# Dynamic filter: nine taps of a position side by side in SBUF, and ScalarE's chunk work on five tiles

**Profile.** The page is one execution under the profiler, slowest core; times in us unless marked ns, Lnnn a source line. Parts: engine busy times, 40 slices in busy tenths (PEclk is TensorE's granted clock), DMA queues, the critical chain, the costliest instruction groups (busy, mean ns, idle before and its releaser), DMA issues. The chain is left out here.

```text
span 21043.1 us, 315281 instructions
## 1 busy us (share of the span) xinstructions
PE 17608.9 (84%) x107478; PEld 12840.6 (61%) x107478; DVE 15597.5 (74%) x13587; ACT 11882.1 (56%) x14272; POOL 9704.4 (46%) x8332
## 2 busy tenths in 40 slices
PE   1777768888887888888888888888888889999998
PEld 0333337777776666666666666666666679973333
DVE  7888864444446999999999999999999932224444
ACT  1777765455554555555555555555555532237776
POOL 0555541111113666666666666666666610002222
PEclk9999989999998898998888898888888989999999
DMA  7444433333332111111111111111111135544444
GB/s 277 159 158 160 157 128 81 79 81 79 77 81 46 31 31 29 29 29 29 29 29 30 32 30 29 29 29 29 29 29 30 31 109 149 151 159 184 181 185 169
DMA packets 986354, 1796.95 MB, mean 85 GB/s; under 512 B 47889, under 2 KB 837009, under 8 KB 878674
## 3 DMA queue, kind: packets, MB, share of 16 engines
q1 hardware_dynamic: 528722, 1109.94, 17.4%
q10 hardware_dynamic: 456704, 674.29, 10.7%
HBM read 970.85 MB, written 813.21 MB: 85 GB/s over the span
## 5 line engine op out<-in xcount | busy, mean ns | idle before, releaser
L1016 PE MATMUL df_ps_logit<-df_hidden,df_filter_w 65*128 (+1 forms) x28800 | 4889.1, 328 | 945.1 <-ACT df_terms L1063 813.2
L1016 PEld LDWEIGHTS df_ps_logit<-df_hidden,df_filter_w 65*128 65x128 f32 x28800 | 4445.3, 202 | 1441.8 <-issue 1438.2
L1190 DVE TENSOR_REDUCE df_sums<-df_terms 128x1512 f32 (+1 forms) x1600 | 4834.3, 3021 | 0.0
L1063 ACT ACTIVATE df_terms<-df_ps_logit 128x1512 f32<-128x1512 f32 x1600 | 2290.6, 1432 | 4002.8 <-PE df_ps_logit L1026 3960.5
L1126 POOL TENSOR_TENSOR df_partial<-df_products 128x672 f32<-128x672 f32 x1600 | 2592.9, 1621 | 2785.7 <-DVE df_products L1186 2781.4
L1007 PE MATMUL df_ps_conv<-df_plane,df_conv_w 128*64 128x168 f32 x28800 | 2815.4, 347 | 59.9 <-DMA df_plane<-polar_scratch 56.9
L1186 DVE TENSOR_TENSOR df_products<-df_terms,df_ps_window 128x1512 f32<-128x1512 f32 x1600 | 2755.8, 1722 | 146.2 <-ACT df_ps_window L1069 97.0
L1172 DVE TENSOR_REDUCE df_largest<-df_ps_logit 128x168 bf16<-128x1512 f32 x1600 | 2760.6, 1725 | 82.3 <-PE df_ps_logit L1016 77.3
L1007 PEld LDWEIGHTS df_ps_conv<-df_plane,df_conv_w 128*64 128x64 f32 x28800 | 2177.6, 156 | 1007.1 <-issue 888.9
L832 DVE COPY fs_mirrored<-fs_by_col 128x256 f32<-128x256 f32 x1024 | 719.0, 748 | 2026.9 <-ACT fs_by_col L744 2025.3
L1460 POOL TENSOR_TENSOR ff_x<-ff_y,ff_x 128x512 f32<-128x512 f32 x512 | 644.8, 1270 | 3369.8 <-DMA ff_x<-image_scratch 1838.3
(11 more groups left out here) (171 smaller groups left out, 29501.8 us busy)
## 6 DMA issues: line engine op xcount, KB each, us to landing
df_plane<-polar_scratch SPq DMA_DIRECT2D x320, 486.0 KB, 6.0
filtered_scratch<-df_turned SPq DMA_DIRECT2D x320, 420.0 KB, 4.5
st_x<-in_x SPq DMA_DIRECT2D x64, 2048.0 KB, 7.3
sc_x<-in_x SPq DMA_DIRECT2D x128, 1024.0 KB, 4.8
y_scratch<-sc_y ACTq DMA_DIRECT2D x128, 1024.0 KB, 3.9
xn_scratch<-sc_xn ACTq DMA_DIRECT2D x128, 1024.0 KB, 3.9
fs_x<-xn_scratch SPq DMA_DIRECT2D x256, 512.0 KB, 4.6
image_scratch<-is_image ACTq DMA_DIRECT2D x256, 512.0 KB, 3.5
```

What stands on the lines that cost most here:

```text
L1016: ins = pe.matmul(ps_logit[t][:, tap // 3, tap % 3 * TILE:tap % 3 * TILE + TILE], filter_w[:, tap, :], hidden[:, bass.ds(n % 2 * CHUNK + a ...
L1063: act.activation(terms[t][:, :, :].rearrange("p (b c) q -> p b (c q)", b=3), logits(t), ACT.Exp).then_inc(exped, 1)
L1190: dve.tensor_reduce(sums[:, 0, bass.ds(n % 2 * CHUNK + at(it, t), TILE)], w[:, :, :].rearrange("p k q -> p q k"), AX.X, ALU.add).then_inc( ...
```

**Old kernel.**

- median of three runs: 21034.83 us
- profiled execution, its own time: 21044.92 us
- span in its trace: 21043.1 us
- busy in the span: TensorE, VectorE, ScalarE, GpSimd: 84%, 74%, 56%, 46%
- the filter's first and last product chain (VectorE): from 6.6 ms to 17.0 ms

**Task.**

```python
mag, phase = abs(fft) + 1e-8, angle(fft)
h = gelu(conv2d(concat([mag, phase], 1), fgn1_w, fgn1_b, 'SAME', groups=C))
filters = conv2d(h, fgn2_w, fgn2_b, 'VALID')          # C * 9 * 2 maps
mag_f, phase_f = split(filters, 2, axis=1)
mag_f = softmax(mag_f.reshape(B, C, 9, Hf, Wf), axis=2)
phase_f = softmax(phase_f.reshape(B, C, 9, Hf, Wf), axis=2)
fm = sum(unfold_k(mag) * mag_f, axis=2)               # nine shifted copies
fp = sum(unfold_k(phase) * phase_f, axis=2)
fc = complex(fm * cos(fp), fm * sin(fp))
```

**Change tried.**

`terms` and `products` become [128, 168, 9]: the nine taps of a position lie side by side. The exponential reads PSUM position by position (inner step 168 words, runs of three, banks apart) and writes straight on. The sum on VectorE reads straight on. The product takes the window in the same order. `partial` becomes [128, 168, 4], and GpSimd's four additions read and write rows of 4, of 2 and of 1 element. ScalarE's logarithm and inverse are cut into halves of 840: one after tile 1, three pieces after tile 2; the copy comes after tile 6, |phase| after tile 7, the sine after tile 8. GpSimd's multiplications with the inverted sums come after tiles 3 and 4, and both with the sine and cosine after tile 9. VectorE's clamp comes after tile 5.

```diff
--- before.py
+++ after.py
@@ -891,9 +891,9 @@
 
         sums = m.sb("df_sums", [P, 2, 2 * CHUNK])
         turned = m.sb("df_turned", [P, CHUNK])
-        terms = [m.sb(f"df_terms{t}", [P, TAPS, TILE]) for t in range(2)]
-        products = [m.sb(f"df_products{t}", [P, TAPS, TILE]) for t in range(2)]
-        partial = m.sb("df_partial", [P, 4, TILE])
+        terms = [m.sb(f"df_terms{t}", [P, TILE, TAPS]) for t in range(2)]
+        products = [m.sb(f"df_products{t}", [P, TILE, TAPS]) for t in range(2)]
+        partial = m.sb("df_partial", [P, TILE, 4])
         largest = [m.sb(f"df_largest{t}", [P, TILE], BF16) for t in range(2)]
         group_of = m.sb("df_group_of", [P, C])
         conv_taps = m.sb("df_conv_taps", [P, TAPS])
@@ -921,7 +921,7 @@
 
         tile_of = lambda n, it, t: n * TILES + it * 2 + t
         at = lambda it, t: it * (2 * TILE) + t * TILE
-        logits = lambda t: ps_logit[t][:, :, 0:T3]
+        by_position = lambda t: ps_logit[t][:, :, 0:T3].rearrange("p b (c q) -> p q b c", q=TILE)
 
         def schedule(eng, tile_step, between, after):
 
@@ -1060,7 +1060,7 @@
                     T = tile_of(n, it, t)
                     act.wait_ge(weight_summed, T + 1)
                     act.wait_ge(shifted, T + 1)
-                    act.activation(terms[t][:, :, :].rearrange("p (b c) q -> p b (c q)", b=3), logits(t),
+                    act.activation(terms[t][:, :, :].rearrange("p q (b c) -> p q b c", b=3), by_position(t),
                                    ACT.Exp).then_inc(exped, 1)
 
                     act.wait_ge(multiplied, T + 1)
@@ -1073,21 +1073,33 @@
 
                 def between(n, tile):
                     base = n % 2 * CHUNK
+                    half = CHUNK // 2
+                    w_half = lambda h: sums[:, 0, bass.ds(base + h * half, half)]
+
+                    def logarithm(h):
+                        act.activation(w_half(h), w_half(h), ACT.Ln).then_inc(log_taken, 1)
+
+                    def invert(h):
+                        act.wait_ge(log_taken, n * 2 + (h + 1))
+                        act.sem_inc(log_seen, 1)
+                        act.activation(w_half(h), w_half(h), ACT.Exp, scale=-1.0).then_inc(inverted, 1)
+
                     if tile == 1:
-
-                        w = sums[:, 0, bass.ds(base, CHUNK)]
                         act.wait_ge(weight_summed, n * TILES + (TILES + 2))
-                        act.activation(w, w, ACT.Ln).then_inc(log_taken, 1)
-                        act.wait_ge(log_taken, n + 1)
                         act.sem_inc(log_seen, 1)
-                        act.activation(w, w, ACT.Exp, scale=-1.0).then_inc(inverted, 1)
-                    elif tile == 5:
-
+                        logarithm(0)
+                    elif tile == 2:
+                        logarithm(1)
+                        invert(0)
+                        invert(1)
+                    elif tile == 6:
                         act.wait_ge(filtered, n + 1)
-                        act.activation(turned[0:C, :], turned[C:P, :], ACT.Abs).then_inc(quarter_step, 1)
+                        act.sem_inc(log_seen, 1)
                         act.activation(sums[C:P, 1, bass.ds(base, CHUNK)], sums[0:C, 1, bass.ds(base, CHUNK)],
                                        ACT.Copy).then_inc(trig_done, 1)
                     elif tile == 7:
+                        act.activation(turned[0:C, :], turned[C:P, :], ACT.Abs).then_inc(quarter_step, 1)
+                    elif tile == 8:
 
                         act.wait_ge(quarter_step, n + 1)
                         act.activation(turned[:, :], turned[:, :], ACT.Sin, bias=quarter[:, 0:1],
@@ -1123,32 +1135,33 @@
                     p = products[t]
                     pool.wait_ge(multiplied, T + 2)
                     pool.wait_ge(sum_done, T + 2)
-                    pool.tensor_tensor(partial[:, :, :], p[:, 0:4, :], p[:, 4:8, :], ALU.add).then_inc(sum_step, 1)
+                    pool.tensor_tensor(partial[:, :, :], p[:, :, 0:4], p[:, :, 4:8], ALU.add).then_inc(sum_step, 1)
                     pool.wait_ge(sum_step, T * 3 + 1)
-                    pool.tensor_tensor(partial[:, 0:2, :], partial[:, 0:2, :], partial[:, 2:4, :], ALU.add).then_inc(sum_step, 1)
+                    pool.tensor_tensor(partial[:, :, 0:2], partial[:, :, 0:2], partial[:, :, 2:4], ALU.add).then_inc(sum_step, 1)
                     pool.wait_ge(sum_step, T * 3 + 2)
-                    pool.tensor_tensor(partial[:, 0, :], partial[:, 0, :], partial[:, 1, :], ALU.add).then_inc(sum_step, 1)
+                    pool.tensor_tensor(partial[:, :, 0], partial[:, :, 0], partial[:, :, 1], ALU.add).then_inc(sum_step, 1)
                     pool.wait_ge(result_done, n)
                     pool.wait_ge(sum_step, T * 3 + 3)
-                    pool.tensor_tensor(sums[:, 1, bass.ds(n % 2 * CHUNK + at(it, t), TILE)], partial[:, 0, :],
-                                       p[:, 8, :], ALU.add).then_inc(sum_done, 1)
+                    pool.tensor_tensor(sums[:, 1, bass.ds(n % 2 * CHUNK + at(it, t), TILE)], partial[:, :, 0],
+                                       p[:, :, 8], ALU.add).then_inc(sum_done, 1)
 
                 def between(n, tile):
                     base = n % 2 * CHUNK
                     half = CHUNK // 2
                     first, second = (sums[:, 1, bass.ds(base + h * half, half)] for h in range(2))
-                    if tile == 2:
-                        pool.wait_ge(inverted, n + 1)
+                    if tile == 3:
+                        pool.wait_ge(inverted, n * 2 + 1)
                         pool.wait_ge(sum_done, n * TILES + (TILES + 2))
                         pool.sem_inc(inverse_seen, 1)
-                        pool.tensor_tensor(first, first, sums[:, 0, bass.ds(base, half)], ALU.mult)
-                    elif tile == 3:
+                        pool.tensor_tensor(first, first, sums[:, 0, bass.ds(base, half)], ALU.mult).then_inc(divided, 1)
+                    elif tile == 4:
+                        pool.wait_ge(inverted, n * 2 + 2)
+                        pool.sem_inc(inverse_seen, 1)
                         pool.tensor_tensor(second, second, sums[:, 0, bass.ds(base + half, half)], ALU.mult).then_inc(divided, 1)
-                    elif tile == 8:
+                    elif tile == 9:
                         pool.wait_ge(trig_done, n * 2 + 2)
                         pool.sem_inc(trig_seen, 1)
                         pool.tensor_tensor(turned[:, 0:half], turned[:, 0:half], first, ALU.mult)
-                    elif tile == 9:
                         pool.tensor_tensor(turned[:, half:], turned[:, half:], second, ALU.mult).then_inc(result_done, 1)
 
                 schedule(pool, tile_step, between, nothing)
@@ -1169,7 +1182,7 @@
 
                 def find_max(T, t):
                     dve.wait_ge(logit_mm, T + 1)
-                    dve.tensor_reduce(largest[t][:, :], logits(t).rearrange("p b (c q) -> p q b c", q=TILE),
+                    dve.tensor_reduce(largest[t][:, :], by_position(t),
                                       AX.XY, ALU.max).then_inc(max_done, 1)
 
                 def tile_step(n, slot, it, t, steps_left):
@@ -1178,22 +1191,22 @@
                         find_max(T + 1, 1 - t)
                     first = ps_window[:, 0:TILE]
                     window = bass.AP(tensor=first.tensor, offset=first.offset,
-                                     ap=[list(first.ap[0]), [EDGE, 3], [1, 3], [1, TILE]])
+                                     ap=[list(first.ap[0]), [1, TILE], [EDGE, 3], [1, 3]])
                     w = terms[t]
                     dve.wait_ge(exped, T + 3)
                     dve.wait_ge(windowed, T + 1)
                     dve.wait_ge(sum_done, T + 1)
-                    dve.tensor_tensor(products[t][:, :, :].rearrange("p (a b) q -> p a b q", a=3),
-                                      w[:, :, :].rearrange("p (a b) q -> p a b q", a=3), window,
+                    dve.tensor_tensor(products[t][:, :, :].rearrange("p q (a b) -> p q a b", a=3),
+                                      w[:, :, :].rearrange("p q (a b) -> p q a b", a=3), window,
                                       ALU.mult).then_inc(multiplied, 1)
                     dve.wait_ge(result_done, n)
                     dve.tensor_reduce(sums[:, 0, bass.ds(n % 2 * CHUNK + at(it, t), TILE)],
-                                      w[:, :, :].rearrange("p k q -> p q k"), AX.X, ALU.add).then_inc(weight_summed, 1)
+                                      w[:, :, :], AX.X, ALU.add).then_inc(weight_summed, 1)
 
                 def between(n, tile):
-                    if tile == 4:
+                    if tile == 5:
                         dve.wait_ge(stored, n * 32 + 16)
-                        dve.wait_ge(divided, n + 2)
+                        dve.wait_ge(divided, n * 2 + 3)
                         dve.tensor_scalar(turned[C:P, :], sums[C:P, 1, bass.ds(n % 2 * CHUNK, CHUNK)], PI_BELOW,
```

**Forecast.** VectorE was taken to set the filter's pace, 64.7 us per chunk. 50.5 + 3.8 + 1.9 + 1.5 = 57.7 us, 7.0 less, by 160 chunks 1,120 us: 19,915 us, range about 19,350 to 20,600.

**After the run.** Faster: a run takes 2.8% less time than it did.

| | median, us | lowest to highest | profiled execution |
|---|---|---|---|
| before | 21034.47 | 21032.3 to 21045.36 | 21044.92 |
| after | 20445.12 | 20428.43 to 20458.63 | 20458.63 |

The ratio is 0.9718 (95% interval 0.9702 to 0.9735): 589 us less. The forecast was 1,120 less, 19,915; the time lies in the range, and the gain is about half of the one forecast.

A forecast was written before the change was run, and what follows sets the result against it.

The forecast's parts named there:

- The sum: VectorE's sum per tile, read straight: about 1.73 us in place of 3.02, removing 1.3 us per tile.
- Product and maximum: VectorE's other two operations per tile: 1.73 us each now; the product's new window order was charged nothing.
- The exponential: ScalarE's exponential per tile, reading PSUM at a step and writing straight: 1.43 us, unchanged.
- The rival in which it pays for its step: ScalarE's exponential takes 3.0 us, the loop 6.7 per tile; 22,070 us in all; chance 0.08.
- The additions: GpSimd's four additions per tile: 4.63 us in place of 4.00, 0.47 ns per hop in each input.
- it sets the pace: GpSimd bounds the filter, every read element paying: 61.5 us per chunk with its waits, 20,520 us; chance 0.18.
- it pays at each row's start: GpSimd's short rows cost at their start; at 5 ns per row 81 us per chunk, 23,700 us; chance 0.08.
- The wait for `result_done`: VectorE's first sum of a chunk waits for GpSimd's multiplications behind tile 9: 3.8 us more per chunk.
- The clamp's wait for the inverted sums: VectorE's clamp behind tile 5 waits for GpSimd's multiplications after tiles 3 and 4: 1.9 us per chunk.
- the loop of subtraction, exponential and logits: TensorE and ScalarE beside VectorE: 5.14 us per tile, 55.6 per chunk with ScalarE's two blocks, under VectorE's sum.
- TensorE's clock: 0.89 of 2.4 GHz in the filter, 0.68 behind a gap; fewer small gaps help, the new wait hurts; no charge.
- 1.5 us of idle time: VectorE's idle time per chunk, waits for ScalarE and TensorE, kept as it was before the change.

The follow-up runs named there:

- e8: Changed kernel with Identity for Gelu and sine in the filter, no table loads there, and a third buffer of df_sums; 19366.6 us, 0.9216 of before.
- e3: Changed kernel with Identity for Gelu and sine in the filter and the four table loads per chunk dropped; 19791.86 us, 0.9414 of before.
- e7: Changed kernel with 16 matmuls of zeros on TensorE in tiles 4 and 9 of each chunk, where it would wait; 19920.72 us, 0.9476 of before.
- e5: Changed kernel with a third buffer of df_sums and the credit of result_done raised by one; 20344.76 us, 0.9671 of before.

**Why the prediction was right in sign and half right in size.**

- **The sum**: 1.73 forecast, 1721 ns measured. Product and maximum unchanged, as forecast (1727, 1725 ns). VectorE's own 50.5 us per chunk holds: e8 comes within 3.6 us of it, and the 3.6 are idle time and the longer clamp above.
- **The exponential**: 1.43 forecast, 1431 ns. The rival in which it pays for its step fell. The Trainium skill's rule for PSUM (Advanced Engine Details and Errata, PSUM cachelines) spoke for that rival; the trace does not bear it out, for ScalarE no more than for VectorE.
- **The additions**: 4.63 forecast, 4.00 measured. This was mis-sized, in the kernel's favour. A hop was charged 0.47 ns in every input. By the medians of the four lines, the first is 1610 ns (1620 before), the second 746, the third 492 (539 before) and the fourth, whose second input steps by nine words, 812. Only the last got dearer (538 before), and the second (900 before) and third gave most of it back. Both rivals on GpSimd, that it sets the pace or that it pays at each row's start, fell with it. The Trainium skill's rule for reads with an inner step over 8 bytes (GPSIMD Engine Reference, performance pitfalls) has third and fourth dearer; the trace has that of the fourth only.
- **The wait for `result_done`**: there, at its place, 1.15 us per chunk where 3.8 was forecast. The working by queue holds for a VectorE that has no other waits: with 4.00 us of additions it gives 3.2, and e3 shows such a wait of 3.24 us. In the changed kernel VectorE's other waits let GpSimd catch up; where these shrink, in e3 and e7, the wait grows to 342 and 318 us. e5 puts its worth at 100 us.
- **The clamp's wait for the inverted sums**: 1.9 forecast; there was none. With 4.00 us of additions the same working gives 0.6, and even e3, where VectorE waits little, has 44.9 us of it in all, 0.6 at most.
- **The step that failed** is the loop of subtraction, exponential and logits. Its 5.14 us per tile came out to the hundredth in the stretch above, and the gaps that the two blocks of ScalarE open came near, 2.1 us each forecast, 2.1 and 1.7 measured. But I put it at 55.6 us per chunk "beside the path", charged TensorE's clock nothing, and kept 1.5 us of idle time. Measured, VectorE waits 1,418 us for ScalarE and TensorE, 8.9 per chunk, 7.4 more than I kept. A block costs the loop 5.2 or 3.8 us on average (7.9 in the one shown) and not 2.1, since the gap that it makes is followed by matmuls at up to twice their time. The rows for this stood in the prediction: 4.36 us behind a gap of 1.95, against 2.83. Then the loop had slack under VectorE's 64.7 us, and I carried "no charge" into a kernel in which that slack is gone. e7 shows it: it leaves the block, takes most of the slow matmuls away, and the chunk comes to 57.6 us.
- The terms together: 57.7 - 2.65 (the first wait) - 1.9 (the second) + 7.4 (idle ahead of products and maxima, above the 1.5 kept) = 60.55; 0.3 of the 60.9 have no term. So the forecast was nearer than its parts: two waits too dear made good more than half of the idle time that was missing. That 57.7 forecast and 57.6 of e7 agree is chance: e7 still has idle time that I had not charged, and lacks waits that I had.
- What would have been better: the loop as the path that sets the end, 51.4 us, and for each gap what the rows show behind one. With the means that the changed kernel shows, 5.2 and 3.8 us, that is 60.4 us per chunk, and 60.9 were measured. The rows of before could not give these means, but a loop of 51.4 us with 4.2 of blocks and the slow logits of the earlier trace rows behind each, 1.5 us more, would have given 58.6 with this loop as the bound.

**What to carry to other kernels.**

When the leading engine gets faster, price the loop beside it again with its gaps in it, and at the clock that the trace shows behind them: a row that is harmless under slack is a term of the sum once the slack is gone. A short stall of TensorE cost two to four times its length here, and idle matmuls in it, or fewer turns of the loop, paid for themselves. Test layout and order apart: the order cost 258 us with one layout and won 310 with the other.
